# Routing of the last two batches of layer 0: a program, banks and buffers of its own, paddings from two queues, positions re-based in the next stage

## The chip, the cores and the metric

The kernel runs on 1 core of a Trainium2 chip. The metric is the device time of one execution in microseconds. Before the change it is 1196.3 us, the median of 3 runs (1195.16 to 1200.6). Five engines run programs of their own and meet in semaphores: PE (TensorE, matrix products), DVE (VectorE), ACT (ScalarE), POOL (GpSimd) and SP, which only issues DMAs.

## The reference, cut to what matters

The kernel computes two layers over x of 8 batches of 256 rows by 256. Layer 0 is masked attention against a context, added to x, and then a mixture of 8 experts of which every row uses two:

```python
x = x + jnp.tanh(g_xattn[0]) * _L0_xattn_ref(_layernorm(x, axis=-1), ctx_1024, ctx_1024, ...)
x = x + jnp.tanh(g_ffn[0]) * _L0_ffn_ref(_layernorm(x, axis=-1), ...)
...
    # inside _L0_ffn_ref
    xn = rms_norm(x, norm_scale)
    scores = (xn @ w_router.T).astype(jnp.float32)
    scores_topk, idx = jax.lax.top_k(scores, TOP_K)
    weights = jax.nn.softmax(scores_topk, axis=-1)
    ...
    up = moe_linear(xf, ids, w_up)
    u, gate = jnp.split(up, 2, axis=-1)
    h = u * jax.nn.silu(gate)
    down = moe_linear(h, ids, w_down)
    ...
    return out + skip
```

Layer 1 (attention with 16 heads of 64, then a dense network with expert corrections) is not touched.

## The kernel before, in words

There are three stages, each a block of programs that begins when all engines have finished the one before. `phase_a` is layer 0's attention and the routing, `phase_b` the experts, `phase_c` layer 1.

In `phase_a` every engine runs `batch(b, ...)`, 8 steps of two heads each. Inside a batch's steps lies work of earlier batches: of batch b-1 the tail of the attention (`post`), of batch b-2 the routing (`tail`). Tables (`PE_A`, `ACT_A`, `DVE_A`) say at which step each job is issued. An engine runs its instructions strictly in the written order, so a wait holds everything written behind it. After the last batch with heads (B - 1, which is 7) two more calls, `batch(B, ..., heads=False)` and `batch(B + 1, ...)`, run the same tables with the heads left out: they finish the attention and the routing of batch 7 and the routing of batches 6 and 7.

The jobs of one batch after its heads, in the order in which the data goes: `values` (probabilities times V, L939); `rT` and `bc` turn the inverse sums of the softmax and spread them over the rows (L836, L841), DVE multiplies (L630) into `oTn`; `wo0` and `wo1` are the output projection of the two row tiles (L847), DVE adds x into `xp` (L636) and takes mean and variance (L639, L641); POOL makes the root in `post_root` (L415, L416); `expert_rows` scales the rows into `xs` (L601); `x2T` turns them (L857, taken by ACT at L491); `rt` is the product with the router (L866); DVE picks the first expert (`first_of`, L612 to L616) and the second (`second_choice`); `rank` counts rows per expert on PE (L873 to L877) and `ranks` reads it (L664, L666); `positions` gives the places of the rows (L678); POOL's `scatter` writes them to the buffer `rows_in` in DRAM with 4 indirect DMAs per batch (L435). POOL's `post_skip` adds the other branch of the row (L426, L429).

`Family` is a group of jobs that share PSUM banks in a fixed order. `post` (rT, bc, wo0, wo1) and `route` (rt, rank) share bank 7, so waits keep them apart: `bc` of a batch waits for `rt` of the batch before, and `wo0` for `rank` of the batch before. `xp`, `xs`, `mv2` and `lnw2` are one buffer each, so batch 7 waits until batch 6 has been read, and `xs` also until its scatter has landed. `gap`, `mix` and `pos_all` hold the routing of all batches for later stages.

When the counts are final, DVE writes the first free place of each expert to `padi` (L752), SP reads them one by one and pads each expert's rows with 128 rows of zeros (L344, L345), and DVE makes the table of expert tiles (L759 to L785), then moves all positions to the packed layout (`moved`, L791 to L798) and makes the mixing weights (L801 to L804). The positions and weights are read in `phase_c` only. The stage ends (L222) when POOL's scatters and SP's paddings have landed and every engine has drained. `phase_b` begins with two loads of `xg` (L1023), which PE turns (L1108) and multiplies (L1116), ACT applies silu (L1068) and DVE multiplies (L1089).

Of the kernel before, what the change touches and what calls it, by code (L numbers as in the profile page):

```python
# [35 lines left out]
U32 = mybir.dt.uint32  # L36
# [177 lines left out]
def phase_a(nc, v):  # L214
# [7 lines left out]
    with ExitStack() as ctx:  # L222
# [52 lines left out]
        padi = sb("padi", [1, E], I32)  # L275

# [25 lines left out]
        crow_ready, sel_done = sem("crow_ready"), sem("sel_done0")  # L302

        def keep_free(eng, b, p):
# [9 lines left out]
        def _(sp):  # L314
# [34 lines left out]
        def _(pool):  # L349
# [58 lines left out]
            def post_root(b0):  # L408

                w = lnw2  # L410
                pool.wait_ge(stats2_ready, b0 + 1)
                if later(b0):
                    pool.wait_ge(xs_ready, b0)
                step.hold()
                step.done(pool.tensor_scalar(w[:, 0, :], mv2[:, :, 1], 1.0 + RMS_EPS, RMS_EPS * LN_EPS, ALU.mult, ALU.add))  # L415
                pool.tensor_tensor(w[:, 1, :], w[:, 0, :], nhalf[:], ALU.pow).then_inc(root2_ready, 1)  # L416
                step.done(pool.tensor_scalar(w[:, 2, :], mv2[:, :, 1], LN_EPS, None, ALU.add))
# [13 lines left out]
            def scatter(b0):  # L431
                pool.wait_ge(pos_ready, b0 + 1)
                step.hold()
                for j in range(2 * TT):
                    pool.indirect_dma_start(rows_in, bass.IndirectOffsetOnAxis(ap=pos4[:, j:j + 1], axis=0),  # L435
                                            xs[:, j % TT, :], None).then_inc(scattered, 16)
# [31 lines left out]
            batch(B, True, True, False)  # L468
            batch(B + 1, True, False, False)
# [3 lines left out]
        def _(act):  # L473
# [10 lines left out]
            def consume(f, job, bt):  # L484

                r = f.bank(job)
# [73 lines left out]
            batch(B, True, True, False, heads=False)  # L560
            batch(B + 1, True, False, False, heads=False)
# [5 lines left out]
        def _(dve):  # L567
# [28 lines left out]
            def expert_rows(b0):  # L596

                dve.wait_ge(root2_ready, b0 + 1)
                dve.wait_ge(scattered, b0 * (32 * TT) + 16)
                for t in range(TT):  # L600
                    ins = dve.tensor_scalar(xs[:, t, :], xp[:, t, :], mv2[:, t, 0:1], lnw2[:, 1, t:t + 1],  # L601
                                            ALU.subtract, ALU.mult)
# [18 lines left out]
            def consume(f, job, bt):  # L621
                r = f.bank(job)
# [9 lines left out]
                if job in ("wo0", "wo1"):  # L632
                    t = int(job[2])
                    dve.wait_ge(x_shifted, bt + 1)
                    dve.wait_ge(xp_used, bt + 1)
                    dve.scalar_tensor_tensor(out=xp[:, t, :], in0=r[:, 0:D], scalar=gates[:, 0:1], in1=tile_of(bt)(t),  # L636
                                             op0=ALU.mult, op1=ALU.add).then_inc(f.taken_of(job), 1)
                    f.wait_taken(dve, job, bt)
                    step.done(dve.bn_stats(st2[:, t, :], xp[:, t, :]))  # L639
                    step.hold()  # L640
                    ins = dve.bn_aggr(mv2[:, t, :], st2[:, t, :])  # L641
# [16 lines left out]
            def ranks(bt):  # L658

                f, job = fam["route"], "rank"  # L660
                r = f.bank(job)
# [6 lines left out]
            def positions(bt):  # L668
# [7 lines left out]
                dve.wait_ge(scattered, bt * (32 * TT) + 16)  # L676
                dve.tensor_copy(pos_all[:, :, bass.ds(bt * TT, TT)], posf[:])
                dve.tensor_copy(pos4[:], posf[:].rearrange("p c t -> p (c t)")).then_inc(pos_ready, 1)  # L678
# [108 lines left out]

            move = small[:, 40:48]
            moved = tab2[:, 0:2 * NT * E].rearrange("p (i e) -> p i e", e=E)
            all_rows = pos_all[:].rearrange("p c t -> p (c t)")  # L790
            dve.tensor_copy(moved[:, :, E - 1], all_rows)  # L791
# [1121 lines left out]
```

## Time and profile before

| | us |
|---|---|
| median of 3 runs | 1196.3 |
| the profiled execution | 1197.55 |
| its span, first to last instruction | 1195.7 |
| busy: PE, DVE, ACT, POOL | 1051.5, 682.1, 495.1, 195.8 |
| from the last exponential of the heads to the first product of an expert | 273.3 to 317.6 |

PE is busy for 88% of the span. The page's slices show the place of the change: around 300 us PE and its clock are low.

```profile
PE   3798888885399999993799999999999999999987
...
PEclk9799999986599999997799999999999999999998
```

Each digit is one fortieth of the span, 29.9 us, in tenths. The eleventh of them (299 to 329 us) holds the end of the routing, the meeting of the engines and the first expert tile.

### The profile page before, as it was taken

What the parts mean: (1) busy time and instruction counts of PE and PEld (TensorE: products, weight loads), DVE (VectorE), ACT (ScalarE), POOL (GpSimd) and SP (SyncE); (2) the same over time, 40 slices, a digit from 0 to 9 for tenths busy, and PEclk for the clock granted to TensorE, in tenths of its full rate; (3) what the DMA queues carried; (4) which work ended last, traced back from release to release, by engine and by line L of the source; (5) the groups of instructions that cost most, each with busy time, mean ns of one, the idle gap of its engine ahead of it and who ended that gap; (6) DMA issues with size and microseconds to landing.
All of it is one profiled execution on the core that took longest, in us unless ns stands there. A gap on an engine that the chain in (4) does not pass through costs nothing. (4 is left out here: it accounts for less than half of the span.)

```text
span 1195.7 us, 23529 instructions
## 1 busy us (share of the span) xinstructions
PE 1051.5 (88%) x7574; PEld 789.0 (66%) x7575; DVE 682.1 (57%) x1584; ACT 495.1 (41%) x1649; POOL 195.8 (16%) x252
## 2 busy tenths in 40 slices
PE   3798888885399999993799999999999999999987
PEld 2566666663166666662677788787887878878765
DVE  2556666654322222224667786776867778676753
ACT  2576766661122222223353443433435344343312
POOL 4204444425100000003240100111001110000000
PEclk9799999986599999997799999999999999999998
DMA  8700000000411111113300000101001010000000
GB/s 278 277 10 28 26 26 26 26 10 26 150 45 44 44 44 44 48 44 117 112 28 1 28 1 1 36 0 35 0 0 35 0 35 0 9 1 1 10 9 10
DMA packets 38770, 49.84 MB, mean 42 GB/s; under 512 B 6432, under 2 KB 33440, under 8 KB 38720
## 3 DMA queue, kind: packets, MB, share of 16 engines
q1 hardware_dynamic: 34352, 40.28, 10.2%
q0 software_dynamic: 3120, 8.52, 2.2%
q8 instruction: 29, 0.48, 0.2%
q10 hardware_dynamic: 1248, 0.40, 0.1%
q14 instruction: 21, 0.17, 0.1%
HBM read 36.60 MB, written 12.58 MB: 41 GB/s over the span
## 5 line engine op out<-in xcount | busy, mean ns | idle before, releaser
L1436 ACT ACTIVATE prob<-heads_bank,nmax 128x256 f32<-128x256 f32 x256 | 119.9, 477 | 142.5 <-DVE nmax L1680 142.5
L1116 PE MATMUL heads_bank<-w_up,xgT 128*128 x236 | 110.7, 606 | 0.8 <-ACT xgT L1062 0.8
L523 ACT ACTIVATE prob<-heads_bank,nmax 128x128 f32<-128x128 f32 (+1 forms) x256 | 105.2, 440 | 8.3 <-DVE nmax L714 8.3
L1089 DVE TENSOR_TENSOR hh<-heads_bank,sg 128x512 f32<-128x512 f32 x39 | 27.0, 692 | 141.0 <-ACT sg L1068 141.0
L1686 DVE COPY wv<-heads_bank 128x512 f32<-128x512 f32 x128 | 87.7, 685 | 9.5 <-PE heads_bank L1825 8.4
L1680 DVE TENSOR_REDUCE nmax<-heads_bank 128x2 f32<-128x512 f32 x128 | 82.0, 683 | 18.2 <-PE heads_bank L1836 16.6
L1825 PE MATMUL heads_bank<-ident,prob 128*128 128x128 f32 x512 | 84.0, 287 | 3.2 <-DVE wv L1686 3.1
L1825 PEld LDWEIGHTS heads_bank<-ident,prob 128*128 128x128 f32 x512 | 53.7, 140 | 36.8 <-issue 20.0
L1116 PEld LDWEIGHTS heads_bank<-w_up,xgT 128*128 128x128 f32 x236 | 44.4, 195 | 49.7 <-issue 49.7
L1128 PE MATMUL bank<-w_dn,hT 128*128 x312 | 73.9, 380 | 0.9 <-DVE hT L1096 0.9
L1849 PE MATMUL heads_bank<-wv,V 128*64 128x256 f32 x512 | 69.6, 392 | 0.0
L727 DVE COPY pT<-bank 128x384 f32<-128x384 f32 x64 | 35.7, 557 | 56.8 <-PE bank L899 55.4
L1411 ACT ACTIVATE pre<-pre 128x256 f32<-128x256 f32 x64 | 26.7, 418 | 96.5 <-DVEq L1636 96.5
L1299 POOL TENSOR_SCALAR lnw<-mv 128x2 f32<-128x2 f32 x16 | 3.6, 222 | 377.1 <-DVE mv L1478 220.7
L915 PE MATMUL heads_bank<-kT,qz 32*64 32x64 f32 (+3 forms) x1024 | 58.3, 316 | 7.8 <-ACT kT L501 7.2
L1591 DVE TENSOR_TENSOR qk_lo<-bank,qk_hi 128x512 fp32r<-128x512 f32 x64 | 44.2, 691 | 30.5 <-ACT qk_hi L1394 29.3
L1807 PE MATMUL bank<-wd,hT 128*128 128x256 f32 x256 | 59.2, 386 | 2.4 <-DVE hT L1570 2.4
L1128 PEld LDWEIGHTS bank<-w_dn,hT 128*128 128x128 f32 x312 | 56.3, 190 | 7.6 <-issue 1.6
L1782 PE MATMUL bank<-wo,wk 128*128 128x256 f32 x256 | 58.0, 379 | 0.6 <-DVE xp L1610 0.6
L523 ACT ACTIVATION_READ_ACCUMULATOR prob<-heads_bank,nmax 128x1 f32 x256 | 57.6, 225 | 0.0
L1807 PEld LDWEIGHTS bank<-wd,hT 128*128 128x128 f32 x256 | 48.6, 194 | 9.1 <-issue 2.8
L1782 PEld LDWEIGHTS bank<-wo,wk 128*128 128x128 f32 x256 | 47.5, 190 | 6.9 <-DVE xp L1610 1.0
(299 smaller groups left out, 2681.9 us busy)
## 6 DMA issues: line engine op xcount, KB each, us to landing
w_up<-w_upT SPq DMA_DIRECT2D x8, 1024.0 KB, 14.4
xg<-rows_in SPq DMA_DIRECT2D x39, 128.0 KB, 2.0
rows_out<-yy SPq DMA_DIRECT2D x39, 128.0 KB, 1.7
w_dn<-w_downT SPq DMA_DIRECT2D x8, 512.0 KB, 12.3
cT<-ctxT SPq DMA_DIRECT2D x8, 256.0 KB, 2.8
cT_raw<-ctxT SPq DMA_DIRECT2D x8, 256.0 KB, 2.8
out<-ob SPq DMA_DIRECT2D x8, 256.0 KB, 2.1
x_all<-x SPq DMA_DIRECT2D x1, 1792.0 KB, 10.7
```

What stands on the lines that cost most here:

```text
L523: return act.activation(prob[:, 2 * (p % 2) + i, c0:c1], S_BANK[2 * (p % 2) + i][:, c0:c1], ACT.Exp, bias=nmax[:, p % 2, t, i:i + 1], accu ...
L915: ins = mm(S_BANK[j][CHUNK * n:CHUNK * n + CHUNK, o0:o0 + seen], qz[rows, c, a, q0:q0 + CHUNK], kT[rows, c, 0:seen], start=True, stop=True)
L1116: ins = pe.matmul(o[:], xgT[:, u, c * P:c * P + P], w_up[:, bass.ds(e * (DC * 2 * HID) + (c * 2 * HID + half * HID), HID)], start=c == 0, ...
L1128: ins = pe.matmul(Y_BANK[:, 0:D], hT[:, u, c * P:c * P + P], w_dn[:, bass.ds(e * (HC * D) + c * D, D)], start=c == 0, stop=c == HC - 1)
L1436: ins = act.activation(prob[:, s % 4, t * S:t * S + S], S_BANK[s % 2][:, t * S:t * S + S], ACT.Exp, bias=nmax[:, s % 4, t:t + 1], accum_ou ...
L1591: dve.tensor_tensor(qk[1][:, p % 2, :], r[:], qk[0][:, p % 2, :].bitcast(F32), ALU.subtract).then_inc(taken, 1)
L1680: dve.tensor_reduce(nmax[:, (s + h) % 4, :], S_BANK[h][:].rearrange("p (t k) -> p t k", t=TT), AX.X, ALU.max, negate=True).then_inc(nmax_r ...
L1686: dve.tensor_copy(pT[:, (s - 2) % NPT1, :], T_BANK[:]).then_inc(pT_taken, 1)
L1782: ins = mm(r[:, 0:D], oTn[:, g, t * P:t * P + P], wo[:, g, :], start=g == 0, stop=g == NP1 - 1)
L1807: ins = mm(r[:, 0:D], hT[:, c, t * P:t * P + P], wd[:, c, :], start=c == 0, stop=c == FC - 1)
L1825: ins = pe.transpose(o[:, kt * S + t * P:kt * S + t * P + P], p[:, t * S + kt * P:t * S + kt * P + P], ident[:])
L1849: ins = mm(O_BANK[HD1 * j:HD1 * j + HD1, 0:S], V[:, g // 2 % 2, kt, g % 2 * P + HD1 * j:g % 2 * P + HD1 * j + HD1], pT[:, (2 * g + j) % NP ...
```

## The change

The last two calls of `batch` are gone on all engines and a written order stands in their place. `x2T`, `rt`, `wo0`, `wo1` and `rank` get banks of the heads, which are free by then (`S_BANK`, `T_BANK`). Batch 7 has `xp_last`, `xs_last` (laid over `prob` and `qz`), `mv2_last`, `lnw2_last` and `pos4_last`, so that waits for the buffers of batch 6 fall away. The other branch of batch 7's rows is made by ACT from a scale and a bias that POOL computes. SP pads experts 0 to 3, ACT experts 4 to 7. Re-basing and mixing weights move to the beginning of DVE's program of `phase_b`.

```diff
+        xp_last = prob[:].rearrange("p g k -> p (g k)")[:, 0:TT * D].rearrange("p (t d) -> p t d", t=TT)
+        xs_last = qz[:].rearrange("p c a s -> p (c a s)")[:, 0:TT * D].rearrange("p (t d) -> p t d", t=TT)
...
+        def pad(eng, experts):
+
+            for e in experts:
+                row = eng.value_load(padi[0:1, e:e + 1], min_val=0, max_val=PAD_ROW - P)
+                eng.dma_start(rows_in[bass.ds(row, P), :], zrow[:]).then_inc(padded, 16)
...
         @block.sync
...
-            for e in range(E):
-                row = sp.value_load(padi[0:1, e:e + 1], min_val=0, max_val=PAD_ROW - P)
-                sp.dma_start(rows_in[bass.ds(row, P), :], zrow[:]).then_inc(padded, 16)
+            pad(sp, range(0, E // 2))
             sp.wait_ge(padded, 16 * E)
...
         @block.gpsimd
...
-            batch(B, True, True, False)
-            batch(B + 1, True, False, False)
+            post_skip(B - 2)
+            post_root(B - 1)
+            last_skip()
+            scatter(B - 2)
+            scatter(B - 1)
             pool.wait_ge(scattered, 16 * (2 * NT + 1))
...
         @block.scalar
...
-            batch(B, True, True, False, heads=False)
-            batch(B + 1, True, False, False, heads=False)
+            N = B * NPAIR
+            keep_free(act, B, 0)
+            act.wait_ge(pT_ready, N * 2 - 1)
+            act.copy(pT[:, 2 * KEPT_AT[NPAIR - 1], :], T_BANK[0][:, 0:384]).then_inc(pT_first, 1)
+            consume(fam["turn2"], "x2T", B - 2, S_BANK[0])
+            act.wait_ge(out_ready, B * 2)
+            fam["post"].wait_taken(act, "bc", B - 2)
+            act.copy(oT[:, 1, :], O_BANK[:, 0:S]).then_inc(out_taken, 1)
+            consume(fam["turn2"], "x2T", B - 1, S_BANK[0])
+            act.wait_ge(skip_ready, 1)
+            for t in range(TT):
+                act.activation(x_all[:, (B - 1) * TT + t, :], xp_last[:, t, :], ACT.Identity,
+                               bias=lnw2_last[:, 6, t:t + 1], scale=lnw2_last[:, 5, t:t + 1])
+            act.wait_ge(tables_done, 2)
+            act.wait_ge(pads_done, 1)
+            pad(act, range(E // 2, E))
...
         @block.vector
...
-            batch(B, True, True, False, heads=False)
-            batch(B + 1, True, False, False, heads=False)
+            dve.wait_ge(probs_ready, B * NH)
+            invert(1)
+            keep_free(dve, B, 0)
+            dve.wait_ge(pT_ready, N * 2)
+            dve.tensor_copy(pT[:, 2 * KEPT_AT[NPAIR - 1] + 1, :], T_BANK[1][:, 0:384]).then_inc(pT_last, 1)
+            expert_rows(B - 2)
+            consume(fam["post"], "rT", B - 1)
+            consume(fam["post"], "bc", B - 1)
+            consume(fam["route"], "rt", B - 2, S_BANK[1])
+            for t in range(TT):
+                consume(fam["post"], f"wo{t}", B - 1, S_BANK[2 + t])
+            second_choice(B - 2)
+            expert_rows(B - 1)
+            ranks(B - 2, T_BANK[0])
+            positions(B - 2)
+            consume(fam["route"], "rt", B - 1, T_BANK[1])
+            second_choice(B - 1)
+            ranks(B - 1, S_BANK[1])
+            positions(B - 1)
...
         @block.tensor
...
                 if job == "bc":
-                    if later(bt):
+                    if later(bt) and not last(bt):
                         fam["route"].wait_taken(pe, "rt", bt - 1)
...
-            batch(B, True, True, False, heads=False)
-            batch(B + 1, True, False, False, heads=False)
+            turn(B, 0)
+            fill(fam["turn2"], "x2T", B - 2, S_BANK[0])
+            fill(fam["post"], "rT", B - 1)
+            values(1, B - 1, False, False, False)
+            fill(fam["post"], "bc", B - 1)
+            fill(fam["route"], "rt", B - 2, S_BANK[1])
+            for t in range(TT):
+                fill(fam["post"], f"wo{t}", B - 1, S_BANK[2 + t])
+            fill(fam["route"], "rank", B - 2, T_BANK[0])
+            fill(fam["turn2"], "x2T", B - 1, S_BANK[0])
+            fill(fam["route"], "rt", B - 1, T_BANK[1])
+            fill(fam["route"], "rank", B - 1, S_BANK[1])
```

On PE, behind the values of batch 7, there stood before (L866 rt of batch 6, L841 bc, L873 to L877 rank of batch 6, L847 wo0 and wo1):

```order
L866 MATMUL bank<-wr,x2T 128x8 [waits post_taken,x2T_taken,route_taken]
L866 MATMUL bank<-wr,x2T 128x8 x3
L841 MATMUL bank<-rT,sel 128x256 [waits route_taken,post_taken]
L841 MATMUL bank<-rT,sel 128x256
L873 MATMUL bank<-hot,tri 128x8 [waits post_taken,hot_ready,route_taken]
L874 MATMUL bank<-hot,tri 128x8
L875 MATMUL bank<-hot,ones 128x8
L876 MATMUL bank<-hot,ones 128x8
L877 MATMUL bank<-hot,ones 128x8
L847 MATMUL bank<-wo,oTn 128x256 [waits route_taken,post_taken]
L847 MATMUL bank<-wo,oTn 128x256
L847 MATMUL bank<-wo,oTn 128x256 [waits post_taken]
```

and now (L889 bc, L913 rt, L897 wo0 and wo1, L920 to L924 rank):

```order
L889 MATMUL bank<-rT,sel 128x256 [waits post_taken]
L889 MATMUL bank<-rT,sel 128x256
L913 MATMUL heads_bank<-wr,x2T 128x8 [waits x2T_taken]
L913 MATMUL heads_bank<-wr,x2T 128x8 x3
L897 MATMUL heads_bank<-wo,oTn 128x256 [waits post_taken]
L897 MATMUL heads_bank<-wo,oTn 128x256 x3
L920 MATMUL bank<-hot,tri 128x8 [waits hot_ready]
L921 MATMUL bank<-hot,tri 128x8
L922 MATMUL bank<-hot,ones 128x8
L923 MATMUL bank<-hot,ones 128x8
L924 MATMUL bank<-hot,ones 128x8
L906 MATMUL heads_bank<-ident,qz 128x128 [waits xs_ready]
```

`bc` stands ahead of `rt`, and both projections stand ahead of `rank`, in banks of their own and with one wait for the two.

On DVE, from batch 6's positions to the rows of batch 7, there stood before (L674, L677, L678 positions, L636 projection taken, L639 and L641 statistics, L601 rows):

```order
L674 TENSOR_REDUCE posf<-rw 128x2
L677 CAST pos_all<-posf 128x2x2 [waits scattered,vec_step_a]
L678 CAST pos<-posf 128x4
L636 SCALAR_TENSOR_TENSOR xp<-bank,gates,x_all 128x256 [waits xp_used,x_shifted,post_ready]
L639 BN_STATS st<-xp 128x6 [waits post_taken]
L641 BN_AGGR mv<-st 128x2 [waits vec_step_a]
L636 SCALAR_TENSOR_TENSOR xp<-bank,gates,x_all 128x256 [waits xp_used,x_shifted,post_ready]
L639 BN_STATS st<-xp 128x6 [waits post_taken]
L641 BN_AGGR mv<-st 128x2 [waits vec_step_a]
L601 TENSOR_SCALAR xs<-xp,mv,lnw 128x256 [waits scattered,root2_ready]
L601 TENSOR_SCALAR xs<-xp,mv,lnw 128x256
```

and now, from the first projection on (L683 projection taken, L686 and L688 statistics, L699 second choice of batch 6; then its end, L702 and L703, L646 rows of batch 7, L711 ranks of batch 6):

```order
L683 SCALAR_TENSOR_TENSOR prob<-heads_bank,gates,x_all 128x256 [waits x_shifted,post_ready,vec_step_a]
L686 BN_STATS st<-prob 128x6 [waits post_taken]
L688 BN_AGGR mv_last<-st 128x2 [waits vec_step_a]
L683 SCALAR_TENSOR_TENSOR prob<-heads_bank,gates,x_all 128x256 [waits x_shifted,post_ready]
L686 BN_STATS st<-prob 128x6 [waits post_taken]
L688 BN_AGGR mv_last<-st 128x2 [waits vec_step_a]
L699 SCALAR_TENSOR_TENSOR rw<-oh,lg 128x16
...
L702 TENSOR_TENSOR hot<-oh 128x16 [waits vec_step_a]
L703 TENSOR_TENSOR gap<-r 128x2
L646 TENSOR_SCALAR qz<-prob,mv_last,lnw_last 128x256 [waits root2_ready]
L646 TENSOR_SCALAR qz<-prob,mv_last,lnw_last 128x256
L711 TENSOR_TENSOR rw<-bank,base 128x16 [waits route_ready]
```

The projection and statistics of batch 7 stand ahead of the second choice, ranks and positions of batch 6; the rows of batch 7 no longer wait for `scattered`.

## Rows read from the trace of the kernel before

**Rows 1.** The page: its head.
```profile
span 1195.7 us, 23529 instructions
```

**Rows 2.** Stages: busy us (and instructions) of PE, PEld, DVE, ACT, POOL; then PEclk, DMA share, GB/s.
```profile
276.00:279.00 3.00, 3.00 (x35) 1.66 (x33) 0.82 (x2) 0.31 (x1) 2.91 (x3) 0.50 0.00 0
...
279.00:282.00 3.00, 1.71 (x17) 1.26 (x10) 1.53 (x7) 0.37 (x1) 0.80 (x1) 0.98 0.00 0
...
324.00:500.00 176.00, 174.80 (x662) 108.06 (x661) 42.21 (x61) 45.34 (x122) 0.00 (x0) 1.00 0.15 45
...
304.00:306.00 2.00, 0.00 (x0) 0.00 (x0) 1.86 (x5) 0.00 (x0) 1.46 (x2) 0.50 0.67 228
```

**Rows 3.** The timeline, 273 to 282: start, duration, engine, line, out<-in, count, idle before.
```profile
273.97 0.74 DVE L601 TENSOR_SCALAR xs<-xp,mv,lnw 128x256 f32<-128x256 f32 x2 [0.78 <-POOL lnw L416]
...
274.75 0.56 DVE L727 COPY pT<-bank 128x384 f32<-128x384 f32 x1
...
276.45 2.79 PE L939 MATMUL bank<-pT,V 128*32 128x256 f32 x32
...
280.59 0.47 PE L841 MATMUL bank<-rT,sel 128*128 128x256 f32 x2 [0.36 <-DVE lg L645]
...
281.51 0.69 DVE L630 TENSOR_TENSOR oTn<-oT,bank 128x512 f32<-128x512 f32 x1
```

**Rows 4.** The timeline: the output projection and its statistics, around 229 and 284 to 290.
```profile
228.85 1.13 PE L847 MATMUL bank<-wo,oTn 128*128 128x256 f32 x4 [1.36 <-DVE base L666]
...
284.16 0.16 DVE L666 TENSOR_TENSOR base<-base,bank 128x8 f32<-128x8 f32 x1
...
284.46 2.04 PE L847 MATMUL bank<-wo,oTn 128*128 128x256 f32 x4 [0.56 <-DVE base L666]
...
289.20 0.48 DVE L636 SCALAR_TENSOR_TENSOR xp<-bank,gates,x_all 128x256 f32<-128x256 f32 x1 [1.37 <-PE bank L847]
...
290.28 0.18 DVE L641 BATCH_NORM_AGGREGATE mv<-st 128x2 f32<-128x6 f32 x1
```

**Rows 5.** The timeline, 291 to 302: the last batch after its statistics.
```profile
291.12 0.72 POOL L416 TENSOR_TENSOR lnw<-lnw,nhalf 128x2 f32<-128x2 f32 x1
...
292.31 0.73 DVE L601 TENSOR_SCALAR xs<-xp,mv,lnw 128x256 f32<-128x256 f32 x2 [1.85 <-DMA rows_in<-xs,pos]
...
293.15 1.09 PE L857 MATMUL bank<-ident,xs 128*128 128x128 f32 x4 [3.99 <-issue]
...
301.15 0.16 DVE L678 CAST pos<-posf 128x4 uint32<-128x4 f32 x1
```

**Rows 6.** The timeline, 302 to 312, and the time to landing on line L435.
```profile
302.36 9.04 SPq L345 DMA_DIRECT2D rows_in<-zrow  x8
...
306.07 0.96 POOL L435 DMA_INDIRECT rows_in<-xs,pos  x1 [0.30 <-issue]
...
DMA to landing us min/median/max: 2.4/2.4/2.9
```

**Rows 7.** Instructions on the lines that close a stage: durations ns, first and last start.
```profile
L222 POOLq DRAIN  x1: 2772/2772/2772, 308.7 to 308.7; - x1
...
L222 SPq DRAIN  x1: 7/7/7, 312.9 to 312.9; - x1
...
L978 POOLq DRAIN  x1: 34/34/34, 313.1 to 313.1; - x1
...
L1156 POOLq DRAIN  x1: 3323/3323/3323, 1165.4 to 1165.4; - x1
```

**Rows 8.** The timeline, 307 to 325: the re-basing, the first expert tile.
```profile
307.23 0.18 DVE L791 CAST tab<-pos_all 128x32 f32<-128x32 uint32 x1
...
310.17 0.17 DVE L804 TENSOR_TENSOR mix<-mix,gap 128x16 f32<-128x16 f32 x1
...
317.59 6.61 PE L1116 MATMUL heads_bank<-w_up,xgT 128*128 x8 [0.82 <-ACT xgT L1062]
...
324.87 0.69 DVE L1089 TENSOR_TENSOR hh<-heads_bank,sg 128x512 f32<-128x512 f32 x1 [14.53 <-ACT sg L1068]
```

More of the change, by code:

```diff
@@ L302, in phase_a, with last, of @@
         crow_ready, sel_done = sem("crow_ready"), sem("sel_done0")
+        skip_ready = sem("skip_ready0")
+        def last(b):
+            return isinstance(b, int) and b == B - 1
+        def of(b, mine, final):
+            return final if last(b) else mine
         def keep_free(eng, b, p):
@@ L431, in scatter @@
             def scatter(b0):
+                at, rows = of(b0, pos4, pos4_last), of(b0, xs, xs_last)
                 pool.wait_ge(pos_ready, b0 + 1)
@@ L808, in _, with fill @@
             mm = pe.matmul
-            def fill(f, job, bt):
-                r = f.bank(job)
-                f.wait_free(pe, job, bt)
+            def fill(f, job, bt, r=None):
+                own = r is None
+                if own:
+                    r = f.bank(job)
+                    f.wait_free(pe, job, bt)
                 if job == "xT":
@@ L843, in fill @@
                     t = int(job[2])
-                    if t == 0 and later(bt):
+                    if t == 0 and not own:
+                        f.wait_taken(pe, "bc", bt)
+                    elif t == 0 and later(bt):
                         fam["route"].wait_taken(pe, "rank", bt - 1)
@@ L848, in fill @@
                 if job == "x2T":
+                    rows = of(bt, xs, xs_last)
                     pe.wait_ge(xs_ready, bt + 1)
-                    if not isinstance(bt, int) or bt + 2 < B:
+                    if own:
                         fam["proj"].wait_taken(pe, "qk1", bt + 2)
-                    else:
-                        pe.wait_ge(out_taken, B * 2 - 1 + bt + 2 - B)
                     for c in range(DC):
@@ L869, in fill @@
                     pe.wait_ge(hot_ready, bt + 1)
-                    if not isinstance(bt, int) or bt + 1 < B:
+                    if own:
                         fam["post"].wait_taken(pe, "bc", bt + 1)
@@ L985, in experts_program @@
     w_up, w_dn, rows_in, rows_out = (v[k] for k in ("w_up", "w_dn", "rows_in", "rows_out"))
+    tab2, small, pos_all, mix, gap, gates = (v[k] for k in ("tab2", "small", "pos_all", "mix", "gap", "gates"))
     sb = lambda name, shape, dt=F32: ctx.enter_context(nc.sbuf_tensor(name, shape, dt))
@@ L1089, in gated @@
             dve.tensor_tensor(hh[:, u, :], U_BANK[u][:], sg[:, u, :], ALU.mult).then_inc(h_ready, 1)
+        step = Steps(dve, sem("vec_step_b"))
+        tiles_of = small[:, 48:56]
+        move = small[:, 40:48]
+        moved = tab2[:, 0:2 * NT * E].rearrange("p (i e) -> p i e", e=E)
+        all_rows = pos_all[:].rearrange("p c t -> p (c t)")
+        dve.tensor_copy(moved[:, :, E - 1], all_rows)
+        step.done(dve.tensor_scalar(move, tiles_of, float(P), float(CAP), ALU.mult, ALU.subtract))
+        for e in range(1, E):
+            ins = dve.tensor_scalar(moved[:, :, e - 1], moved[:, :, E - 1], float(CAP * e), move[:, e - 1:e],
+                                    ALU.is_ge, ALU.mult)
+        step.done(ins)
+        step.done(dve.tensor_reduce(small[:, 112:144], moved, AX.X, ALU.add))
+        step.done(dve.tensor_copy(all_rows, small[:, 112:144]))
+        dve.wait_ge(v["mixes_done"], 2)
+        step.done(dve.tensor_scalar(mix[:, 0, :], gap[:], 1.0, None, ALU.add))
+        step.done(dve.reciprocal(mix[:, 0, :], mix[:, 0, :]))
+        step.done(dve.tensor_scalar(mix[:, 0, :], mix[:, 0, :], gates[:, 2:3], None, ALU.mult))
+        step.done(dve.tensor_tensor(mix[:, 1, :], mix[:, 0, :], gap[:], ALU.mult))
         gated(0, 0)
```

76 lines of the change are left out of this document (36 added, 40 removed).

## The prediction

> **What bounds the kernel now.** I began with the page's head and slices: 1195.7 us of span [rows 1], PE at 9 tenths nearly everywhere and a hollow around 300 us. The profiled execution took 1197.55 us, 1.85 more than its span and 1.25 more than the median of the runs. Then the stages: from 324 us on PE is busy for 174.80 of 176 us at the full clock [rows 2]. What comes earlier into the experts should therefore arrive at the end unchanged, and the question is by how much the first expert tile (L1116, 317.59) [rows 8] moves. The timeline from 273 to 325 is a single chain through all engines, with PE mostly waiting; I followed it from the end back.
>
> The stage closes when the last engine has drained. SP issues 8 paddings from 302.36 to 311.40 and drains at 312.9; POOL issues its last scatter at 306.07, it lands 2.4 later, and then POOL's drain takes 2.77 us from 308.7 on, to 311.5 [rows 6, 7]. So SP is the last, and POOL stands only 1.4 us behind it. Both began with batch 7's positions, whose cast ends at 301.31 [rows 5]. Ahead of that the chain is: statistics of batch 7 done at 290.46 [rows 4], root at 291.84, rows scaled by 293.04, places by 301.31 [rows 5].
>
> **The change part by part.**
>
> *Start of the end.* Before, DVE scaled batch 6's rows first (to 274.71) and then copied pT (274.75 to 275.31) [rows 3]. Now the copy stands first. Its source was ready about 0.1 us ahead of that start, so I let it end at 275.2 and the rows at 275.85. PE's turning of these rows, rT and the values stand behind this in order, so they begin 1.1 to 1.2 us later: the values at about 277.6 instead of 276.45. They took 2.79 us at 1.2 GHz [rows 3]; the granted clock was 0.50 from 276 to 279 and 0.98 from 279 to 282, after PE had been busy throughout [rows 2]. If the clock comes back at the same place, the last part of the values runs at 2.4 GHz and they end near 279.9.
>
> *Exchange of bc and rt.* bc began at 280.59 behind rt, and the multiply into oTn, held up by DVE's first choice, ran from 281.51 to 282.20 [rows 3]. Now bc follows the values: 279.9, 0.47 long, oTn 280.5 to 281.2. The router product runs on PE beside it and ends near 281.35. The 1.15 us of the start are paid back, with 1 us to spare.
>
> *Projection ahead of rank and positions.* wo0 began at 284.46, only after L666 (284.16), that is after the second choice, rank and ranks of batch 6. Now it can begin at 281.3, and wo1 need not wait until wo0's bank is read. One projection takes 1.13 us at the high clock (the row at 228.85) and 2.04 at the low one (284.46) [rows 4]. What DVE does per tile, from L636 to the end of L641, is 289.20 to 290.46 = 1.26 us [rows 4]. High clock: wo0 read from 282.7 on (DVE's first choice ends there), two times 1.26, statistics done at 285.2, 5.3 us earlier. Low clock: wo1 ends near 285.4, statistics at 286.8, 3.7 earlier. Between bc's end (281.06) and wo0 PE had before only the few small products of rank [rows 3, 4]; now it is busy without a break from 276 to the end of wo1. Therefore I take the high clock, and keep the other end as a rival.
>
> *Root and rows of batch 7.* POOL's root is ready 1.38 us after the statistics (290.46 to 291.84). Before, the rows waited for batch 6's scatter to land, until 292.31; with a buffer of their own they wait for the root alone: 0.4 us gained, since the second choice, now in this gap on DVE with some eight short dependent instructions of 0.2 us (L678's 0.16 and its like) [rows 5], ends about when the root does. From the end of the rows (293.04) to the positions (301.31) are 8.27 us of turning, router product, choices and rank [rows 5]; none of it is removed, PE is nearly idle there, and I leave it at the low clock. Batch 6's ranks and positions, seven more such instructions, lie in DVE's wait for the turning and the router product and cost nothing. The positions come at 301.31 - 5.3 - 0.4 = 295.6, 5.7 us earlier (4.1 at the low clock). I take 5.6.
>
> *POOL.* It loses the large sums of batch 7 and gets three instructions on 128x2, each under the 0.72 of L416 [rows 5]. The factor and these three end near 290, where batch 6's positions are ready too. A scatter of four takes from the positions to the end of the last issue 307.03 - 301.31 = 5.7 us [rows 5, 6], so batch 6's ends near 295, and batch 7's is not held up at 295.7 plus the little that its start takes. If POOL were over 1 us later, the excess would go straight to the end.
>
> *Paddings.* Counted from the positions, SP's drain comes at 312.9 - 301.31 = 11.6 us. Eight issues in 9.04 us are 1.24 from start to start; four fewer take off 4.97: 6.6. ACT has the other four at the same time. The trace shows no load of a register on ACT; nearest are SP's 1.24 per padding, and since the end waits for POOL at 10.2 (311.5 - 301.31) [rows 7], each of ACT's four could take 0.8 us more without cost. DVE, rid of the re-basing, is done at 307.23 - 301.31 = 5.9 [rows 8]. So POOL becomes the last and only 11.6 - 10.2 = 1.4 us are gained of SP's 5. The term hangs on POOL's drain: 2.77 us behind scatters, 0.034 where POOL had done nothing (L978), 3.32 behind its last copy (L1156) [rows 7]. I take the row of the same place; its bounds are 2.7 us more gain and 0.6 less.
>
> The paddings now come twice as dense beside the scatter. From 304 to 306 the core moved 228 GB/s at a DMA share of 0.67 with both queues at work [rows 2], so the engines had room for half as much again, and a landing may come a few tenths later. The Trainium skill ("DMA: Bandwidth & Descriptors", section "Issuing engines are not separate DMA queues") says that issuing from several engines saves only the issuer's time, usually small beside the transfer. By that rule the second queue would bring next to nothing: the paddings would end where they ended, and the 1.4 us are the most it can take from the sum here.
>
> *Re-basing and weights.* From 307.23 to the end of L804 (310.34) DVE works 3.1 us on what only layer 1 reads. Before it hid under SP's paddings, so its removal gives nothing by itself. In the new place it begins with the stage, and DVE's first product there (L1089) starts 12.0 us after SP's drain (324.87 against 312.9) [rows 7, 8]: hidden with over 8 us to spare.
>
> *Sum.* 5.6 + 1.4 = 7.0 us. On the profiled execution 1197.55 - 7.0 = 1190.55; on the median of the runs, 1196.3 - 7.0 = **1189.3 us**.
>
> **The rivals.**
>
> *The projections at the low clock.* For it: the level was low from 276, high from 279 and low again at wo0 (2.04 us) [rows 2, 4]; against it, PE no longer pauses ahead of them. Gain 4.1 + 1.4 = 5.5, time 1190.8. Chance 0.25. On this the Trainium skill ("TensorE: Matmul & The Clock Gate", Part 1) reports that the number of slow products varies from run to run of one kernel; this case has a single profile, so no run here shows it yet.
>
> *The transfers are the limit, not their issue.* For it: three queues write to DRAM together; against it, the share of 0.67. SP's and ACT's landings then fall at 11.6 as before: gain 5.6, time 1190.7. Chance 0.08.
>
> *POOL's drain does not repeat.* If it is something that merely ran beside SP's paddings, POOL is done at 7.2 to 7.4, gain 5.6 + 4.2 = 9.8, time 1186.5. Against it: both drains behind real work are near 3 us [rows 7]. Chance 0.13.
>
> *The change does not do what it says*: a semaphore wait in the new order, such as PE's in-order x2T of batch 6, holds values and bc for several us, and at most 2 us are left: 1194.3 or more. Against it: each new place has its inputs earlier by the above count. Chance 0.06.
>
> *Slower: the clock of the experts.* The stage began at 1.2 GHz, the first 8 products took 6.61 us [rows 8], and from 324 on the clock was 1.00 [rows 2]. Were the low level to stay, each microsecond of PE's work would cost another: the 7 us are eaten once 7 us of products run at half rate beyond what now does, and it decides for slower by over 0.5% from about 13 us on. Time then 1203. Against it: 176 us without one fall. Chance 0.03.
>
> **How the numbers follow.** The forecast has 0.45. A measurement of this kernel cannot tell less than about 0.5%, 6 us, from no change; the border is 1190.3, near the forecast and between it and two rivals. Faster: 0.39 of the forecast's 0.45, 0.11 of the two rivals' 0.33 at 1190.7 and 1190.8, and 0.13 of the drain's, 0.63. Slower 0.03. The rest, 0.34, is no change. The range goes from the drain's case, 1186.3, to 1192.6: the low clock with the later landing of transfers (gain 4.1, 1192.2) and a little of the runs' scatter.
>
> **What would show it.** In the new profile: bc ahead of rt, oTn by 281.2; both projections without a gap, 1.1 us each, from 281.3; statistics at 285.2, batch 7's places at 295.7; SP's and ACT's paddings interleaved, landed by 302.5; POOL's drain as the last, near 305.8; the first expert product near 310.5; L804's successors over by about 309. It is wrong if SP or ACT drains last, if POOL's first scatter of batch 7 follows more than 1 us behind the positions, or if the stage behind it is no longer a shifted copy (its length from first product to the end 878.1 us).

## The result, and the profile after

The changed kernel takes 1190.62 us, the median of 20 runs (1186.46 to 1197.45), the kernel before 1196.92 (20 runs, 1192.09 to 1201.87): a ratio of 0.9948, with a 95% interval of 0.9929 to 0.9967. That is 6.3 us less, by the interval 4 to 8.5. The profiled execution of the changed kernel took 1188.52 us.

The head of its page and the windows for the two stretches that answer to [rows 1, 2]:

```profile
span 1186.8 us, 23522 instructions
...
276.00:279.00 3.00, 3.00 (x43) 2.10 (x41) 1.04 (x3) 0.80 (x3) 2.08 (x2) 0.80 0.02 5
...
279.00:282.00 3.00, 2.44 (x12) 1.79 (x12) 2.57 (x11) 0.00 (x0) 0.00 (x0) 1.00 0.00 0
...
324.00:500.00 176.00, 176.00 (x665) 108.61 (x664) 41.74 (x61) 44.60 (x120) 0.00 (x0) 1.00 0.14 46
```

Behind 324 us the expert stage runs as before, PE busy at the full clock.

The timeline of the changed kernel over the end of the routing, which answers to [rows 3 to 6] (start, duration, engine, line, out<-in, count, idle before). L646 and L675 are `expert_rows` and the multiply into oTn, L897 both projections, L688 the statistics, L434 the root, L726 the positions, L454 the scatter, L328 the paddings:

```profile
273.17 0.56 DVE L801 COPY pT<-bank 128x384 f32<-128x384 f32 x1 [1.18 <-PE bank L946]
...
273.64 0.73 DVE L646 TENSOR_SCALAR xs<-xp,mv,lnw 128x256 f32<-128x256 f32 x2
...
278.15 0.50 PE L889 MATMUL bank<-rT,sel 128*128 128x256 f32 x2
...
278.79 0.69 DVE L675 TENSOR_TENSOR oTn<-oT,bank 128x512 f32<-128x512 f32 x1 [1.38 <-ACT oT L596]
...
279.53 1.99 PE L897 MATMUL heads_bank<-wo,oTn 128*128 128x256 f32 x8
...
283.03 0.18 DVE L688 BATCH_NORM_AGGREGATE mv_last<-st 128x2 f32<-128x6 f32 x1
...
283.69 0.72 POOL L434 TENSOR_TENSOR lnw_last<-lnw_last,nhalf 128x2 f32<-128x2 f32 x1
...
284.52 0.73 DVE L646 TENSOR_SCALAR qz<-prob,mv_last,lnw_last 128x256 f32<-128x256 f32 x2
...
293.26 0.16 DVE L726 CAST pos_last<-posf 128x4 uint32<-128x4 f32 x1
...
294.23 0.96 POOL L454 DMA_INDIRECT rows_in<-qz,pos_last  x1 [1.99 <-DVE pos_last L726]
...
298.03 0.96 POOL L454 DMA_INDIRECT rows_in<-qz,pos_last  x1 [0.30 <-issue]
...
294.41 4.10 ACTq L328 DMA_DIRECT2D rows_in<-zrow  x4
...
294.48 4.07 SPq L328 DMA_DIRECT2D rows_in<-zrow  x4
```

The reader should see three things. The projections (L897) are now one group of 8 products in 1.99 us, at the high clock, where before two of 4 took 2.04 (284.46, [rows 4]) and 2.08 us with a gap. The second of them, in the kernel before:

```profile
287.09 2.08 PE L847 MATMUL bank<-wo,oTn 128*128 128x256 f32 x4 [0.58 <-DVE xp L636]
```

The rows of batch 7 (284.52) start 0.1 us after the root (283.69 + 0.72). SP and ACT issue their four paddings side by side.

How the stage closes, and the start of the next:

```profile
L222 POOLq EVENT_SEMAPHORE  x2: 17/17/17, 303.7 to 303.8; - x2
...
L222 SPq DRAIN  x1: 7/7/7, 300.4 to 300.4; - x1
...
L222 POOLq DRAIN  x1: 2772/2772/2772, 300.9 to 300.9; - x1
...
303.95 0.20 DVE L1154 CAST tab<-pos_all 128x32 f32<-128x32 uint32 x1 [4.68 <-PEq L222]
...
306.91 0.18 DVE L1167 TENSOR_TENSOR mix<-mix,gap 128x16 f32<-128x16 f32 x1
...
304.64 1.91 SPq L1081 DMA_DIRECT2D xg<-rows_in  x2
...
308.80 6.64 PE L1194 MATMUL heads_bank<-w_up,xgT 128*128 x8 [0.82 <-ACT xgT L1120]
```

A drain is the instruction (DRAIN) with which an engine closes its program of a stage. POOL's starts at 300.9, takes 2.77 us as in [rows 7], and is the last; SP drained at 300.4.

The whole program up to the last turning of the probabilities is the same in both kernels, but it does not take the same time in each execution. So the profiles are compared from there, from the start of the last six transposes of `prob` (T in the table, at 273.80 before, 272.22 after). "End of stage" is POOL's first event after its drain; U is the first product of an expert.

| us from T | oTn done | statistics | positions | end of stage | U | from U to the end |
|---|---|---|---|---|---|---|
| before | 8.40 | 16.66 | 27.51 | 39.2 | 43.79 | 878.1 |
| before, second profile | 8.20 | 16.46 | 27.29 | 38.9 | 43.57 | 877.6 |
| after | 7.26 | 10.99 | 21.20 | 31.5 | 36.58 | 878.0 |
| after, second profile | 8.31 | 13.60 | 23.79 | 34.1 | 39.01 | 879.0 |

In the first pair the change gains 7.2 us up to U, in the second 4.6. The spans of the first pair differ by 8.9, because T itself came 1.6 us earlier, which is not the change's doing.

### The profile page after: what moved, and what is told of

It is laid out like the page before. It is cut to its first block and busy times, and to the rows that moved or that the text cites. A ratio compares the mean times of both kernels' runs of the same rounds, so it can differ in the third digit from the quotient of the medians.

```text
span 1186.8 us, 23522 instructions
## 1 busy us (share of the span) xinstructions
PE 1050.2 (88%) x7574; PEld 788.8 (66%) x7575; DVE 681.7 (57%) x1584; ACT 495.9 (42%) x1651; POOL 193.0 (16%) x252
```

## The experiments

**The second padding queue undone.**

```diff
-            pad(sp, range(0, E // 2))
+            pad(sp, range(0, E))
...
-            act.wait_ge(tables_done, 2)
-            act.wait_ge(pads_done, 1)
-            pad(act, range(E // 2, E))
```

> The changed kernel with all 8 paddings back on SP. Theory (the second queue is worth only the distance between SP and POOL's drain): SP drains last again, about 11.6 us after batch 7's positions against 10.3 now, the stage's end 1.3 to 1.5 us later, POOL's drain unchanged at 2.77 us and ended before SP. Rival (the transfers are the limit, not their issue): SP's last padding lands where the last of the two queues lands now, within 0.5 us, and nothing is lost. Time about 1192 by the first, 1190.6 by the second.

Measured: 1189.51 us (8 runs, 1188.29 to 1195.09; ratio 0.9942, interval 0.9917 to 0.9968), which cannot be told from the changed kernel. In the trace SP is the last again; its drain in this kernel, and POOL's:

```profile
L222 POOLq COMPARE_BRANCH  x1: 38/38/38, 299.2 to 299.2; - x1
...
L222 SPq DRAIN  x1: 7/7/7, 303.6 to 303.6; - x1
...
L222 POOLq DRAIN  x1: 2772/2772/2772, 299.4 to 299.4; - x1
```

The positions came at 292.17, so SP is done 11.5 us and the changed kernel's POOL 10.3 us behind them: the second queue is worth 1.2 us in the trace, which the medians of the two kernels cannot resolve. The rival falls: four issues fewer end SP's part 4.4 to 4.6 us earlier. One thing of it is true on a small scale. From POOL's last scatter to the end of its wait are 2.4 us here (296.78 to 299.2) and in both profiles of the kernel before, 2.6 to 3.2 in those with two padding queues.

**The projections behind rank and positions again.** On PE and DVE the jobs of batch 6 go ahead of `wo0` and `wo1`, the banks stay:

```diff
+            fill(fam["route"], "rank", B - 2, T_BANK[0])
             for t in range(TT):
                 fill(fam["post"], f"wo{t}", B - 1, S_BANK[2 + t])
-            fill(fam["route"], "rank", B - 2, T_BANK[0])
...
+            second_choice(B - 2)
+            ranks(B - 2, T_BANK[0])
+            positions(B - 2)
             for t in range(TT):
                 consume(fam["post"], f"wo{t}", B - 1, S_BANK[2 + t])
-            second_choice(B - 2)
             expert_rows(B - 1)
-            ranks(B - 2, T_BANK[0])
-            positions(B - 2)
```

> The changed kernel with rank, second choice, ranks and positions of batch 6 put back ahead of the two projections of batch 7, on PE and DVE. Theory (this order is the main term): the statistics of batch 7 end about 2.5 us later if the projections keep the high clock (the second choice, rank and positions take 3 us on DVE, part of which lies beside the products), and 4 us or more later if the pause of PE lets the clock fall, as in the kernel before (2.0 us per projection instead of 1.1). Rival (the order is nearly free, since the choice of batch 7 waits for PE anyway; own banks and buffers make the gain): under 1 us. Time about 1194 by the first, 1191 by the second.

Measured: 1193.29 us (10 runs; ratio 0.997, 0.9949 to 0.9991). Counted from T: oTn 7.38, statistics 15.33, positions 25.52, U 40.66. The statistics come 4.3 us later than in the changed kernel's first profile. The projections of this kernel on the timeline:

```profile
283.74 0.19 PE L920 MATMUL bank<-hot,tri 128*128 128x8 bf16 x1 [2.76 <-DVE hot L702]
...
283.89 3.76 PE L897 MATMUL heads_bank<-wo,oTn 128*128 128x256 f32 x8
```

3.76 us in place of 1.99: the low clock, after PE had stood still for 2.76 us, as the second half of the expectation had it. The second profile of the changed kernel (below) has the low clock without a pause, so this one profile does not show that the pause did it; the comparison of all profiles below speaks for it. With the old place of the projections 1.3 us are left against the kernel before at the statistics (16.66 to 15.33). Their place makes the rest. From oTn to the statistics are 7.95 us here, 3.73 in the changed kernel's first profile and 5.29 in its second, where the projections ran at the low clock too: the place is worth 2.7 us at the same clock and 4.2 with the clock that comes with it. (The statistics of that second profile are only 1.7 us ahead of these, because there the low clock had delayed oTn as well, 8.31 against 7.38.) By the medians it is 2.7 us (1193.29 to 1190.62).

**The paddings and the re-basing alone, in the old order.**

```diff
-            for e in range(E):
-                row = sp.value_load(padi[0:1, e:e + 1], min_val=0, max_val=PAD_ROW - P)
-                sp.dma_start(rows_in[bass.ds(row, P), :], zrow[:]).then_inc(padded, 16)
+            pad(sp, range(0, E // 2))
...
             batch(B + 1, True, False, False, heads=False)
+            act.wait_ge(tables_done, 2)
+            act.wait_ge(pads_done, 1)
+            pad(act, range(E // 2, E))
```

> The kernel before with only the paddings on two queues and the re-basing and weights in the next stage; order, banks and buffers as before. Theory: the positions of batch 7 come as in the kernel before (27.5 us after the last turning of probabilities begins), the end of the stage 10.2 to 10.4 us behind them in place of 11.6, so 1.3 us gained, time about 1195.5. Rival (the end after the positions makes most of the gain): 4 us or more gained here.

Measured: 1195.52 us (10 runs; ratio 0.999, 0.9968 to 1.0011). From T: positions 27.47 as before, end of stage 37.8, U 42.97. The stage ends 10.4 us behind the positions, 1.3 earlier than before; 0.5 of it is lost on the way to U. So the two smaller parts of the change are together worth under 1 us, and its gain lies ahead of the positions.

**The exchange of bc and the router product undone.** On PE, and alike on DVE:

```diff
-            fill(fam["post"], "bc", B - 1)
             fill(fam["route"], "rt", B - 2, S_BANK[1])
+            fill(fam["post"], "bc", B - 1)
```

> The changed kernel with the router product of batch 6 back ahead of bc, on PE and DVE. Theory (the exchange gains what DVE's first choice and the product held up): oTn is finished 8.4 us after the start of the last turning in place of 7.3, and the positions of batch 7 come 22.3 in place of 21.2 us after it. Rival (the first choice has to be made before the projection is read in either order, so only PE's part counts): 21.6 or less. Both terms are read in the trace; one time of one run tells nothing here.

One profile, the time 1188.37 us:

```profile
278.99 0.48 PE L889 MATMUL bank<-rT,sel 128*128 128x256 f32 x2
...
280.41 0.69 DVE L675 TENSOR_TENSOR oTn<-oT,bank 128x512 f32<-128x512 f32 x1
...
281.15 3.44 PE L897 MATMUL heads_bank<-wo,oTn 128*128 128x256 f32 x8 [1.69 <-DVE oTn L675]
```

oTn 9.1, statistics 13.89, positions 24.08, where 22.3 was expected. bc began 1.06 us later than in the changed kernel's first profile, counted from T, and at the same clock (0.48 and 0.50 us long); the multiply then waited for the first choice until 280.41. So oTn is 1.8 us later, more than the 1.1 of the expectation. PE then stood still for 1.69 us, the clock fell, and the projections took 3.44 us. Between oTn and the statistics 4.8 us passed, where that first profile has 3.7. The two parts, 1.8 and 1.1, make the 2.9 us at the positions; behind the statistics nothing is lost (10.2 us in both). The rival (21.6 or less) falls against this profile. Against the changed kernel's second one, where the low clock had held the values too, oTn is 0.8 and the positions 0.3 us later, so what the exchange brings depends on the clock, and this is one profile.

**Second profiles of both kernels.**

> The changed kernel once more, for a second profile. From the start of the last turning: positions of batch 7 at 21.2, end of the stage at 31.5, first expert product at 36.6 us, each within 0.3 us; the projections of batch 7 in about 2.0 us for the two, at the high clock. If the clock's level there is a matter of chance, one more look may show 4 us for the two and positions 1.5 to 2 us later. The start of the last turning itself may fall anywhere from 269 to 277 us, as in the profiles so far, all with the same program up to there.

> The kernel before once more, for a second profile. From the start of the last turning: positions at 27.5, end of the stage at 39.2, first product at 43.8 us, each within 0.3 us; from the end of the stage to the first product 4.6 us if the re-basing at the head of the next stage is what makes it 5.1 in others, and up to 5.1 if that is only scatter.

The kernel before repeated itself within 0.3 us. The changed kernel did not: its positions came 2.6 us later. Windows (columns as in [rows 2]) of this second profile of the changed kernel, and its projections:

```profile
276.00:279.00 3.00, 3.00 (x35) 1.69 (x33) 0.83 (x2) 0.52 (x2) 2.17 (x2) 0.50 0.02 5
...
279.00:282.00 3.00, 3.00 (x13) 2.82 (x13) 1.18 (x4) 0.37 (x1) 0.00 (x0) 0.50 0.00 0
...
281.25 3.36 PE L897 MATMUL heads_bank<-wo,oTn 128*128 128x256 f32 x8
```

PE is busy for all of 276 to 282, and the clock stays at half; the first profile had 0.80 and 1.00 in these windows. Values, bc, router product and projections all run slower, and the two projections take 3.36 us. This is the rival with the low clock, in the same kernel.

How often does that happen? Four of the kernels here have the changed kernel's order on all engines up to the positions and differ only behind them, so they are further executions of the same stretch (us from T; "projections" is the duration of the group of 8):

| | oTn done | projections | statistics | positions |
|---|---|---|---|---|
| after | 7.26 | 1.99 | 10.99 | 21.20 |
| after, second profile | 8.31 | 3.36 | 13.60 | 23.79 |
| one padding queue | 8.31 | 1.97 | 12.41 | 22.36 |
| re-basing back | 7.37 | 2.00 | 11.11 | 21.29 |
| SP waits | 7.42 | 1.99 | 11.16 | 21.36 |
| SP waits, re-basing back | 7.33 | 1.99 | 11.07 | 21.28 |

In the third, values and bc ran at the low clock and the projections at the high one:

```profile
276.59 0.80 PE L886 MATMUL bank<-rT,sel 128*128 128x256 f32 x2
...
278.32 1.97 PE L894 MATMUL heads_bank<-wo,oTn 128*128 128x256 f32 x8
```

So the second profile is the exception: one of six has the projections at the low clock. The two kernels with the rows ahead of the copy (below) have them at the high clock too. That makes seven of the eight profiles in which PE stands still for at most 0.2 us between bc and the projections. In the other five, both of the kernel before, the one with rank first, the old order and the router product first, PE stands still there for 1.7 to 2.8 us, and in all five the projections run at the low clock. In the kernel before:

```profile
283.63 0.17 PE L873 MATMUL bank<-hot,tri 128*128 128x8 bf16 x1 [2.57 <-DVE hot L655]
```

The pause and the low clock go together; what kept the clock low in the eighth, where PE was busy from 275 to 284 at a granted clock of 0.50, no run shows.

The stretch ahead of T is where the executions differ more than by the change. Here it is the second profile of the kernel before, and then its first; T is at 269.70 in the one and 273.80 in the other:

```profile
240.00:272.00 32.00, 25.39 (x286) 18.01 (x285) 21.16 (x63) 21.87 (x88) 11.22 (x15) 0.98 0.05 18
```

```profile
240.00:272.00 32.00, 27.93 (x281) 19.06 (x273) 19.01 (x57) 19.74 (x81) 8.80 (x9) 0.84 0.05 18
```

The program of this stretch is the same, the granted clock 0.98 and 0.84, and PE is busy 2.5 us longer at the lower one. The 4 us between the two T arise in it and are at least in part the clock's. Over all thirteen profiles T lies between 269.7 and 276.4. Behind U there is scatter too: from U to the end are 875.3 to 879.0 us, so a single time says little of a change worth a few us.

**POOL's drain.** SP waits for the scatters, and POOL may drain as soon as it has issued them:

```diff
             scatter(B - 1)
-            pool.wait_ge(scattered, 16 * (2 * NT + 1))
...
             sp.wait_ge(padded, 16 * E)
+            sp.wait_ge(scattered, 16 * (2 * NT + 1))
```

> The changed kernel, with SP instead of POOL waiting for the last scatters to land, so that POOL may drain behind its last issue. Theory A (POOL's drain is a fixed 2.77 us of its own that starts when it is issued): the drain starts 1.9 us earlier, ends near 301.8 on the time scale of the changed kernel's trace, and the stage ends 1.9 us earlier, time about 1188.7. Theory B (the drain waits for something that happens a fixed time after the transfers have landed): the drain is longer by as much as it starts earlier, 4.7 us, and nothing is gained.

Measured: 1189.44 us (10 runs; ratio 0.9947, 0.9924 to 0.997), which cannot be told from the changed kernel. The drain in this kernel:

```profile
L222 POOLq DRAIN  x1: 6690/6690/6690, 298.3 to 298.3; - x1
...
L222 SPq DRAIN  x1: 7/7/7, 303.8 to 303.8; - x1
```

It begins at 298.3, while the sequencer has still to see three scatters executed, and ends at 305.0: 8.7 us behind the positions (296.27), not 10.3. From the end of the last issue (300.88 + 0.96) are 3.15 us. It ends 1.2 us behind SP's drain, which waited for the landing, where in the changed kernel the whole 2.77 us came behind it. So the drain is not a fixed time counted from the landing, and theory B falls; put ahead of the landing it gains 1.5 us in the trace (35.21 us from T to U in place of 36.58). Of theory A the gain holds with 1.5 for its 1.9. A fixed 2.77 us does not: behind the last issue it is 3.15, and up to 3.8 in the kernels below. What POOL does in that time is not shown.

**Re-basing back in the first stage**, in the changed kernel and in the one where SP waits. The same block, moved whole:

```diff
             dve.tensor_copy(exp_tab[:], nxt[0:1, :]).then_inc(mixes_done, 1)
+            move = small[:, 40:48]
+            moved = tab2[:, 0:2 * NT * E].rearrange("p (i e) -> p i e", e=E)
...
-        dve.tensor_copy(moved[:, :, E - 1], all_rows)
-        step.done(dve.tensor_scalar(move, tiles_of, float(P), float(CAP), ALU.mult, ALU.subtract))
...
-        step.done(dve.tensor_tensor(mix[:, 1, :], mix[:, 0, :], gap[:], ALU.mult))
         gated(0, 0)
```

> The changed kernel with the re-basing and the mixing weights back in the first stage, behind the table of tiles. Theory (what is moved lies in the shadow of POOL's drain as it lay in SP's before): DVE is done 9.1 us after batch 7's positions, POOL's drain ends 10.3 us after them as in the changed kernel, so the stage ends at the same place. From the stage's end to the first expert product 4.6 us as in the kernel before, not the 5.0 to 5.1 seen in the four kernels that begin the next stage with this work: 0.4 us less, time within 0.5 us of 1190.6. Rival: the 0.4 us come from elsewhere (the load itself) and stay, 5.0; or DVE becomes the last and 0.5 us or more are lost.

> SP waits for the scatters instead of POOL, and the re-basing and weights are back in the first stage. Theory: with POOL's drain ending 8.7 us behind the positions, DVE, at 9.1, is now the last, and the stage ends about 9.2 us behind them, 0.5 us later than with the work in the next stage; from there 4.6 us to the first product in place of 5.05, so the first product comes 13.8 to 13.9 us behind the positions in both. Rival: DVE's end does not count (8.7), or the start of the next stage stays at 5.05 us (14.3).

Measured: 1189.39 us (7 runs; ratio 0.9927, 0.9904 to 0.9951) and 1186.77 (4 runs; 0.9904, 0.9877 to 0.9931). From the positions to the end of the stage 10.7 and 9.4 us, from there to U 4.7 in both; together 15.4 and 14.0, against 15.4 in the changed kernel and 13.9 where only SP waits. Moving this work changes nothing that can be measured. Back in the first stage it goes with a later end of that stage, by 0.4 us (10.7 for 10.3) and 0.7 (9.4 for 8.7), and with a way to U that is 0.4 us shorter. The expectations had the end unmoved in the one and 0.5 us later in the other. In the first DVE was not the last; its last scatter landed later, 3.2 us behind its issue, and POOL's drain with it. From the end of the stage to U it is 4.6 to 4.8 us in the five profiles without this work at the head of the expert stage and 4.8 to 5.1 in the eight with it. The two ranges touch, so it is not shown that this work delays the first load.

**Batch 6's rows ahead of the copy**, without and with the re-basing at the end of the expert stage. In both SP waits:

```diff
             invert(1)
+            expert_rows(B - 2)
             keep_free(dve, B, 0)
...
-            expert_rows(B - 2)
             consume(fam["post"], "rT", B - 1)
```

> SP waits for the scatters instead of POOL, and DVE scales batch 6's rows ahead of its last copy of pT, as in the kernel before. Theory (the copy ahead of the rows costs what it delays PE's chain): rows of batch 6 end 0.9 us behind the start of the last turning in place of 2.15, the values begin 1.1 us earlier, and batch 7's positions come 20.2 us behind that start in place of 21.2 to 21.4. Rival (the clock takes it back: the values then lie wholly at 1.2 GHz, 2.8 us in place of 2.5, and begin less early because PE then waits for the copy): 20.8 or more. The stage's end 8.7 us behind the positions, as in the kernel where SP waits. Time 1187.9 by the first.

In the second the re-basing block becomes a function, `rebase()`, and is called late in the expert stage:

```diff
             dve.tensor_copy(hT[:, u, :], HT_BANK[u][:]).then_inc(hT_taken, 1)
+            if isinstance(i, int) and i == TILES - 1:
+                rebase()
```

> SP waits for the scatters, the rows of batch 6 go ahead of the copy of pT, and the re-basing and weights stand at the end of DVE's program of the expert stage, behind its last copy of hT, where DVE waited 5 us for the others. Theory (work at the head of DVE's next program delays the first loads by 0.4 us): the first product comes 4.6 us behind the stage's end, and the whole from the start of the last turning to the first product is 20.2 + 8.7 + 4.6 = 33.5 us, against 36.6 in the changed kernel and 43.8 in the one before. The end of the expert stage does not move. Time 1187.5. Rival (the 0.4 us are not this work's): 5.05 us, 34.0 in sum.

Measured: 1185.25 us (6 runs, 1182.97 to 1186.94; ratio 0.9893, 0.9872 to 0.9915) and 1184.89 (6 runs, 1182.65 to 1190.77; 0.9897, 0.987 to 0.9924). Both beat the changed kernel. Of the 5.4 us by which the first does so in the medians, the traces show 2.7 from T to U (36.58 to 33.89), 1.4 of them from the wait on SP; the rest lies where the programs are the same and is scatter or not explained. The rows and the copy in the first of them:

```profile
273.11 0.73 DVE L646 TENSOR_SCALAR xs<-xp,mv,lnw 128x256 f32<-128x256 f32 x2 [0.39 <-POOL lnw L435]
...
273.90 0.56 DVE L802 COPY pT<-bank 128x384 f32<-128x384 f32 x1
...
275.62 2.41 PE L986 MATMUL bank<-pT,V 128*32 128x256 f32 x29
```

From T: oTn 6.33 and 6.38, positions 20.27 and 20.32, U 33.89 and 33.85. The copy ahead of the rows had cost 1.0 us at the positions, near the 1.1 to 1.2 of the prediction's first step. Between the two the place of the re-basing makes no difference: 4.84 and 4.80 us from the end of the stage to U, so the 0.4 us of the expectation were not there to gain. That speaks against the re-basing as what delays the first load.

## Why the prediction was right

It gave 1189.3 us with a range of 1186.3 to 1192.6 and 0.63 for faster by more than 0.5%; measured were 1190.62 and a gain of 6.3 us (0.52%, interval 0.33 to 0.71) where 7.0 were forecast. The chain, the wait that ended last at each step and the order of the sizes were right; two steps were not, and are named. By its steps:

- *Start of the end*: rows of batch 6 1.1 to 1.2 us later. Measured 2.15 us from T against 0.91, 1.24.
- *Exchange of bc and rt*: oTn 1 us earlier. Measured 1.1 (7.26 against 8.40). The exchange alone is 1.8 us at oTn by the one profile without it, less the 1.0 of the start.
- *Projection ahead of rank and positions*: statistics 5.3 us earlier at the high clock, 3.7 at the low one. Measured 5.7 in the first profile, 2.9 in the second (second against second). The mechanism held; the size of the low case was too hopeful, since the low clock there also held values, bc and router product (oTn at 8.31, as late as before), which the step had counted at the high one.
- *Why the high clock*: taken because PE would be busy without a break up to the end of wo1. As a tendency the reason held, seven of eight profiles without a pause against none of five with one; as a certainty it failed, since the second profile has PE without a break and the clock at half until 284. The rival's 0.25 fits one in six (two, with the one whose values alone were slow). The measured gain, 6.3 us, lies between the two pairs' 7.2 and 4.6, and its interval of 4 to 8.5 holds both, so the medians don't tell these cases apart.
- *Root and rows*: measured 2.04 us from the statistics to the rows' end against 2.58, 0.5 gained for 0.4. From the rows to the positions 8.17 for 8.27.
- *POOL*: its new instructions ended at 286.8, the scatter of batch 6 (287.34 to 292.3) was over 1.9 us ahead of batch 7's first (294.23).
- *Paddings*: the end of the stage 10.3 us behind the positions, for 10.2, with POOL's drain the last; its 2.77 us repeated to the nanosecond, so that rival is gone in this form. SP was at 7.0 for 6.6. ACT's four took 4.10 us, SP's 4.07: the load on ACT costs what it costs on SP. The rule of the Trainium skill ("DMA: Bandwidth & Descriptors", section "Issuing engines are not separate DMA queues"), that a second issuer saves only the issuer's time, holds to the letter here, but that time was 1.24 us per padding, not small beside the 2.0 us (median) from a padding's issue to its landing: with one queue SP is done at 11.5, with two at 7.0.
- *Re-basing*: hidden at both places, as far as DVE's own work goes. Not foreseen, and the second step that the traces bear out less well: 5.1 us from the end of the stage to the first product for 4.6, so that in the first pair 0.5 of what was gained at the barrier was gone at U. The way from the barrier was taken as unchanged. Whether the re-basing makes this difference stays open. The 7.0 forecast came within 0.2 us of the first pair's 7.2 because that 0.5 was made up by 0.7 more at the positions (6.3 for 5.6): here two misses cancelled.
- *The stage behind* is a shifted copy: 878.0 us from U to the end for 878.1 in the first pair, 879.0 for 877.6 in the second. The clock of the experts was 1.00 from 324 to 500, so the rival on the slower side found nothing.

## What to carry to other kernels

At the end of a stage, list for every engine when it is done counted from their common cause, the drain included: shortening the last arm gains only its distance to the next one, 1.2 us here, where that arm became 4.5 shorter. Jobs of the older batch that only fill an engine belong behind those of the chain, which was the largest part of this gain; and a wait for a landing is better put on an engine whose drain is short than on GpSimd, 1.5 us here. A term that depends on the matrix engine's clock over a few microseconds needs several profiles before it is booked (two of one kernel would here have made one case in six look like one in two), and where runs differ by 5 us ahead of the change, the trace from a common point tells more than the medians.

## What the hardware showed that was not expected

GpSimd's drain took exactly 2.772 us behind a wait for landed scatters, in all nine profiles where it stood there, and 6.69 to 7.31 us when it was issued ahead of them, ending 3.15 to 3.8 us after the last issue. Where TensorE paused for 1.7 to 2.8 us ahead of the output projections, these ran at the low clock, in five profiles of five; without such a pause they ran at the high one in seven of eight, and in the eighth the granted clock stayed at 0.50 through 9 us of unbroken work. And from the issue of a last scatter to the end of the wait for it were 2.4 us with one queue of paddings beside it, in three profiles, and 2.6 to 3.2 with two, in the six where POOL waited.
